# Sigmoid of beta made once; GpSimd compares and VectorE adds in the table look-up

### What is the reference?

```python
xn = layernorm(x)
beta = sigmoid(betas)                                  # one value for each head and column: (1, H, 1, DV)
# attention with a memory, for each head, segment after segment
    att_dot = softmax(causal(q @ k.T / sqrt(128))) @ v
    att_mem = sigma_q @ mem / (sigma_q @ z)            # sigma = elu + 1
    delta = v - sigma_k @ mem / (sigma_k @ z)
    mem, z = mem + sigma_k.T @ delta, z + sigma_k.sum()
    att = beta * att_mem + (1.0 - beta) * att_dot
s = att.reshape(..., H * DV) @ Wo
# FFN whose weights are looked up in a table of 16 values
w = lut[idx]
g = silu(lut_linear(silu(lut_linear(xn, gate)) * lut_linear(xn, up), down))
out = x + s * g
```

### Which lines change?

The sigmoid of all 16x128 betas is made once near the start, on 16 partitions, written to a DRAM tensor, and each turn loads its part of it by broadcast into `beta`. GpSimd's look-up only compares and multiplies; the first value's result is written straight to w_acc, and three hit buffers take the others in rotation. VectorE adds the 15 hits of a turn at places given by two tables. On VectorE, the first sigma of a step moves to the end of the step before; on ScalarE, the first projection bank is emptied ahead of the second attT copy. TensorE's Wo product goes in two halves at other places instead of in four quarters.

```diff
+    sigmoids = nc.dram_tensor("sigmoids", (H, DK), fp32, kind="Internal").ap()
...
-        hit = sb("hit", [P, 2, LW], fp32, attn)
+        hit = sb("hit", [P, 3, LW], fp32, attn)
...
         rstd = att_mem[:, 1, 1, 0:NT]
+        beta_all = att_mem[0:H, 0, 1, :]
         sig_kn = sb("sig_kn", [P, HU, 3, P], fp32, attn)
...
         delta1 = sb("delta1", [P, HU, BPB, V1], fp32, attn)
-        beta_raw = sb("beta_raw", [P, HW], fp32, attn)
         beta = sb("beta", [P, HW], fp32, attn)
...
                       .then_inc(w_loaded[i], 16)
-                sp.dma_start(beta_raw[:, :], betas.rearrange("a h b v -> (a b) (h v)")
+
+            def load_beta(n):
+                sp.dma_start(beta[:, :], sigmoids.rearrange("(a h) v -> a (h v)", a=1)
                              [:, bass.ds(n * HW, HW)].to_broadcast((P, HW))).then_inc(beta_loaded, 16)
...
             load_block(0)
+            sp.dma_start(beta_all[:, :], betas.rearrange("a h b v -> (a b h) v")).then_inc(betas_in, 16)
             load_weights(0)
...
             indices_in(0)
+            sp.wait_ge(beta_r_done, 1)
+            sp.dma_start(sigmoids[:, :], beta_all[:, :]).then_inc(sigmoids_out, 16)
+            sp.wait_ge(sigmoids_out, 16)
+            load_beta(0)
             sp.wait_ge(xnT_done, NB * NC)
...
                 sp.wait_ge(w_lo_done, n * 3)
+                load_weights(n)
+                sp.wait_ge(vb_done, n * 2 * NB)
                 sp.wait_ge(beta_done, n)
-                load_weights(n)
-                sp.wait_ge(acc_done, n * (LUT + 1))
+                load_beta(n)
+                sp.wait_ge(acc_done, n * (LUT - 1))
                 sp.dma_start(looked_f[:, bass.ds((n - 1) * LW, LW)], w_acc[:, :]).then_inc(looked_out, 16)
...
                 indices_in(n)
-            sp.wait_ge(acc_done, NHP * (LUT + 1))
+            sp.wait_ge(acc_done, NHP * (LUT - 1))
             sp.dma_start(looked_f[:, (NHP - 1) * LW:NW], w_acc[:, :]).then_inc(looked_out, 16)
...
                     pool.wait_ge(idx_now_in, n * 16 + 16)
-                    nc.gpsimd.tensor_tensor(w_acc[:, :].bitcast(i32), idx_now[:, :], idx_now[:, :], ALU.subtract)\
-                        .then_inc(acc_done, 1)
-                nc.gpsimd.tensor_scalar(hit[:, k % 2, :], idx_now[:, :], float(k), lut_bc[:, k:k + 1],
-                                        ALU.is_equal, ALU.mult).then_inc(hit_done, 1)
-
-                pool.wait_ge(acc_done, n * (LUT + 1) + k + 1)
-                pool.wait_ge(hit_done, n * LUT + k + 1)
-                nc.gpsimd.tensor_tensor(w_acc[:, :], w_acc[:, :], hit[:, k % 2, :], ALU.add).then_inc(acc_done, 1)
+                elif k > 3:
+                    pool.wait_ge(acc_done, n * (LUT - 1) + k - 3)
+                    pool.wait_ge(hit_done, n * LUT + k)
+                if k == 0 or k > 3:
+                    nc.gpsimd.tensor_tensor(spare[:, 6:7], eps_t[:, :], eps_t[:, :], ALU.subtract)
+                nc.gpsimd.tensor_scalar(hit[:, k % 3, :] if k else w_acc[:, :], idx_now[:, :], float(k),
+                                        lut_bc[:, k:k + 1], ALU.is_equal, ALU.mult).then_inc(hit_done, 1)
...
                 for t in range(NB):
-                    for _ in range((5, 4, 4, 0)[t] if last else 3 if t != NB - 2 else 2):
+                    w, par, more = hp * NB + t + 1, (t + 1) % 2, not (last and t == NB - 1)
+                    for _ in range((2, 3, 3, 3)[t] if last else (2, 2, 2, 3)[t]):
                         look_up(hp, k)
                         k += 1
-                    pool.wait_ge(acc_done, hp * (LUT + 1) + k + 1)
+                    pool.wait_ge(hit_done, hp * LUT + k)
                     if first_turn and t == 0:
...
                         pool.wait_ge(w_lo_done, 3 * hp + 5)
-                    w, par, more = hp * NB + t + 1, (t + 1) % 2, not (last and t == NB - 1)
                     if more:
                         if t == NB - 1:
-                            pool.wait_ge(beta_c_done, hp + 2)
+                            pool.wait_ge(beta_loaded, 16 * hp + 32)
                         first_values(w, par)
                         scaled_values(w, par, 1)
-                    if not (last and t == NB - 1):
+                    if more:
                         look_up(hp, k)
                         k += 1
-                    if more:
                         scaled_values(w, par, 2)
...
                         split_lo(hp + 1, V_)
-                    if t == NB - 1 and not last:
+                    if t and not (last and t == NB - 1):
                         look_up(hp, k)
...
             pool.wait_ge(zeros_set, 8)
-            pool.wait_ge(beta_c_done, 1)
+            pool.wait_ge(beta_loaded, 16)
             first_values(0, 0, first=True)
...
             turn(NHP - 1, last=True)
-            pool.wait_ge(acc_done, NHP * (LUT + 1))
+            pool.wait_ge(acc_done, NHP * (LUT - 1))
             nc.gpsimd.memset(spare[:, 0:1], 0.0).then_inc(pool_over, 1)
...
-            def beta_exp(n):
-                act.wait_ge(beta_loaded, n * 16 + 16)
-                nc.scalar.activation(beta_raw[:, :], beta_raw[:, :], ACT.Exp, scale=-1.0).then_inc(beta_e_done, 1)
-
             for i in range(3):
...
             std(slice(TPB, NT))
+            act.wait_ge(betas_in, 16)
+            nc.scalar.activation(beta_all[:, :], beta_all[:, :], ACT.Exp, scale=-1.0).then_inc(beta_e_done, 1)
...
                     split_hi(hp + 1, V_)
-                    beta_exp(hp + 1)
                 if front:
...
                     attT(0)
-                    attT(1)
                     if front2:
                         fill_out(u + 2, 0, False)
+                    attT(1)
                 else:
...
             softmax_exp(0, 0)
-            beta_exp(0)
             fill_out(1, 0, False)
...
+            def betas_sigmoid():
+                dve.wait_ge(beta_e_done, 1)
+                nc.vector.tensor_scalar(beta_all[:, :], beta_all[:, :], 1.0, None, ALU.add).then_inc(beta_d_done, 1)
+                dve.wait_ge(beta_d_done, 1)
+                nc.vector.reciprocal(beta_all[:, :], beta_all[:, :]).then_inc(beta_r_done, 1)
+
             def moments(t):
...
-            def betas_sum(n):
-
-                dve.wait_ge(beta_e_done, n + 1)
-                nc.vector.tensor_scalar(beta_raw[:, :], beta_raw[:, :], 1.0, None, ALU.add).then_inc(beta_d_done, 1)
-
-            def betas_inverse(n, h):
-
-                dve.wait_ge(beta_d_done, n + 1)
-                cols = slice(h * DK, (h + 1) * DK)
-                done = nc.vector.reciprocal(beta_raw[:, cols], beta_raw[:, cols])
-                if h == HU - 1:
-                    done.then_inc(beta_r_done, 1)
-
-            def betas_copied(n, first=False):
-
-                dve.wait_ge(beta_r_done, n + 1)
-                if not first:
-                    dve.wait_ge(vb_done, 2 * NB * n)
-                nc.vector.tensor_copy(beta[:, :], beta_raw[:, :]).then_inc(beta_c_done, 1)
-
             def betas_ready(n):
...
-                dve.wait_ge(beta_c_done, n + 1)
-                nc.vector.tensor_scalar(beta_1m[:, :], beta_raw[:, :], -1.0, 1.0, ALU.mult, ALU.add).then_inc(beta_done, 1)
+                dve.wait_ge(beta_loaded, n * 16 + 16)
+                nc.vector.tensor_scalar(beta_1m[:, :], beta[:, :], -1.0, 1.0, ALU.mult, ALU.add).then_inc(beta_done, 1)
                 dve.wait_ge(beta_done, n + 1)
...
-            def step(hp, t, last=False):
+            ADDS = (((), (), (), (1,), (2,)), ((), (3,), (4,), (5,), (6,)), ((), (7,), (8,), (9,), (10,)),
+                    ((11,), (12,), (13,), (14,), (15,)))
+            LAST_ADDS = (((), (), (), (1,), (2,)), ((3,), (4,), (5,), (6,), (7,)), ((8,), (9,), (10,), (11,), (12,)),
+                         ((13, 14, 15), (), (), (), ()))
+
+            def step(hp, t, last=False, last_pair=False):
                 u = hp * NB + t
...
-                if front:
-                    sigma(w, 1 - par, 0)
+                def looked_up(slot):
+
+                    for k in (LAST_ADDS if last_pair else ADDS)[t][slot]:
+                        dve.wait_ge(hit_done, hp * LUT + k + 1)
+                        if k > 1:
+                            dve.wait_ge(acc_done, hp * (LUT - 1) + k - 1)
+                        nc.vector.tensor_tensor(w_acc[:, :], w_acc[:, :], hit[:, k % 3, :], ALU.add)\
+                            .then_inc(acc_done, 1)
+
                 other((0, 1))
...
                 other((2,))
+                looked_up(0)
                 applied(1)
                 other((3,))
-                if t == NB - 1 and not last:
-                    betas_copied(hp + 1)
                 pv(0, 0)
+                looked_up(1)
                 mem_add(1)
...
                 pv(0, 1)
+                looked_up(2)
                 mem_add(2)
...
                         softmax_max(w, 0)
+                looked_up(3)
                 if front:
                     softmax_max(w, 1)
```

(33 more changed lines are left out.)

### What did one profiled run look like?

The page is one execution under the profiler, slowest core; times in us unless marked ns, Lnnn a source line. Parts: engine busy times, 40 slices in busy tenths (PEclk is TensorE's granted clock), DMA queues, the critical chain, the costliest instruction groups (busy, mean ns, idle before and its releaser), DMA issues.

```text
span 923.8 us, 19440 instructions
## 1 busy us (share of the span) xinstructions
PE 870.5 (94%) x6130; PEld 793.0 (86%) x6130; DVE 662.8 (72%) x1697; ACT 558.2 (60%) x1290; POOL 638.6 (69%) x463
## 2 busy tenths in 40 slices
PE   4989999999999999999999999999999999889997
PEld 3768989798979898889888888989898988789997
DVE  7887786878677876877687868786778787643323
ACT  4766666667566666766566656675666575633332
POOL 4399959767786777677968597668867799413223
PEclk9999999999999999999999999999999999999999
DMA  7400001000100010001000100001000000000112
GB/s 235 132 1 1 2 23 44 1 0 0 64 1 0 0 64 1 0 0 64 1 0 0 48 17 0 0 10 55 1 0 0 24 1 1 13 24 12 45 45 58
DMA packets 20698, 22.91 MB, mean 25 GB/s; under 512 B 1600, under 2 KB 18336, under 8 KB 20640
## 3 DMA queue, kind: packets, MB, share of 16 engines
q1 hardware_dynamic: 20640, 22.31, 7.8%
HBM read 15.75 MB, written 2.10 MB: 19 GB/s over the span
## 4 chain that ended last, share of the span: by engine, by line
PE 61%; DVE 15%; ACT 11%; issue 9%; POOL 3%; DVEq 0%; DMA 0%; ACTq 0%; POOLq 0%
PE cb L1164 7%; PE pj L998 7%; PE pj L1000 6%; PE pj L999 6%; PE cb L1176 4%; PE sx L999 4%; PE sx L998 4%; PE sx L1000 4%; PE sx L1045 4%; ACT k_raw L458 2%; ACT prob L527 2%; PE tr L1204 2%; DVE delta L854 2%; ACT r_x L517 2%; ACT attT_hi L458 2%
## 5 line engine op out<-in xcount | busy, mean ns | idle before, releaser
L362 POOL TENSOR_SCALAR hit<-idx_now,small 128x544 f32<-128x544 int32 x128 | 284.1, 2220 | 9.4
L367 POOL TENSOR_TENSOR w_acc<-w_acc,hit 128x544 f32<-128x544 f32 x128 | 175.8, 1373 | 13.5 <-POOL hit L362 0.5
L592 ACT ACTIVATE att_mem<-cb,small 64x128 f32<-64x128 f32 x256 | 92.9, 363 | 54.3 <-DVE delta L854 49.7
L998 PE MATMUL pj<-xT_hi,w_hi 128*128 128x512 f32 x256 | 113.1, 442 | 13.1 <-ACT r_x L517 11.3
L376 POOL TENSOR_TENSOR v_first<-v,beta 64x256 f32<-64x256 f32 x64 | 48.9, 765 | 84.3 <-ACT v L458 52.6
L1000 PE MATMUL pj<-xT_hi,w_lo 128*128 128x512 f32 x256 | 101.9, 398 | 0.0
L999 PE MATMUL pj<-xT_lo,w_hi 128*128 128x512 f32 x256 | 101.4, 396 | 0.0
L854 DVE SCALAR_TENSOR_TENSOR delta<-cb,small,vb 64x128 f32<-64x128 f32 x256 | 89.8, 351 | 11.8
L889 DVE TENSOR_TENSOR attT_lo<-tr,attT_hi 128x512 fp32r<-128x512 f32 x64 | 69.6, 1112 | 36.8 <-ACT attT_hi L458 36.8
L527 ACT ACTIVATE prob<-sx,small 128x128 f32<-128x128 f32 x256 | 75.3, 408 | 34.0 <-DVE small L805 34.0
L451 POOL TENSOR_TENSOR hT_lo<-h_f,hT_hi 128x512 fp32r<-128x512 f32 x24 | 32.4, 1353 | 85.2 <-ACT hT_hi L458 85.2
(11 more groups left out here) (146 smaller groups left out, 2585.2 us busy)
## 6 DMA issues: line engine op xcount, KB each, us to landing
idx_now<-looked SPq DMA_DIRECT2D x8, 272.0 KB, 2.4
looked<-w_acc SPq DMA_DIRECT2D x8, 272.0 KB, 2.4
xn<-in_L_attn_x SPq DMA_DIRECT2D x4, 512.0 KB, 8.5
w_raw<-in_L_attn_Wk SPq DMA_DIRECT2D x8, 256.0 KB, 3.2
w_raw<-in_L_attn_Wq SPq DMA_DIRECT2D x8, 256.0 KB, 3.4
w_raw<-in_L_attn_Wv SPq DMA_DIRECT2D x8, 256.0 KB, 3.8
xn<-in_L_attn_Wo SPq DMA_DIRECT2D x1, 2048.0 KB, 9.6
x_in<-in_L_attn_x SPq DMA_DIRECT2D x16, 128.0 KB, 2.6
```

The source lines that it names most:

```text
L362: nc.gpsimd.tensor_scalar(hit[:, k % 2, :], idx_now[:, :], float(k), lut_bc[:, k:k + 1], ALU.is_equal, ALU.mult).then_inc(hit_done, 1)
L367: nc.gpsimd.tensor_tensor(w_acc[:, :], w_acc[:, :], hit[:, k % 2, :], ALU.add).then_inc(acc_done, 1)
L592: done = nc.scalar.activation(att_mem[rows, h, seg - 1, :], cb[h][rows, b * V1:b * V1 + DK], ACT.Copy, scale=r_den[rows, h, b:b + 1])
L998: mm(out_, a_hi, b_hi, start=first, stop=False)
```

### How long did it take before?

| | |
|---|---|
| median of 3 executions | 926.67 us (926.41 to 926.91) |
| the profiled execution: its time, its span | 925.57 us, 923.8 us |
| busy share: TensorE, VectorE, ScalarE, GpSimd | 94%, 72%, 60%, 69% |
| granted TensorE clock, mean | 0.996 of full speed |
| GpSimd compares, 128x544, 128 of them | 284.1 us, 2220 ns each |
| GpSimd adds into w_acc, 128x544, 128 of them | 175.8 us, 1373 ns each |
| VectorE waits for the score banks (L805), 200 to 800 us | 33.6 us, 26 times |
| VectorE waits for attT_hi (L889), 200 to 800 us | 27.1 us, 31 times |

### What was predicted before the run?

The prediction took TensorE to bound the kernel where the change acts, and summed 926.7 - 9 (bank order) - 2 (delta chain) - 2 (first turn) + 4 (memory waits) to about 918 us, range 908 to 929 us.

### Faster or slower?

Slower: a run takes 2.0% more time than it did.

The changed kernel takes 945.93 us (median of 4, 945.13 to 946.75), beside 926.79 us for the kernel before: ratio 1.0204, 95% interval 1.0185 to 1.0222. That is 19.1 us slower, outside the range and on the other side of what was forecast. The profiled execution has a span of 943.3 us.

A forecast was written before the change was run, and what follows sets the result against it.

The forecast's parts named there:

- The step that failed: On VectorE, near 83% busy: most of the 120 moved adds fall into its waits for the score banks and attT_hi.
- TensorE bounds the kernel: Mid-kernel stretch of 100 us: TensorE is busy for 96.8 us, so only its few per cent of idle time can be won.
- forecast near 83% busy: VectorE's busy share after the change, with the adds taken on and 30 us returned.
- Emptying the first projection bank ahead of the second attT copy: Near each step's head: removes most of 11.3 us of TensorE's projection waits for ScalarE's Relu, counted as 9 us.
- An add of 0.78 us, 94 us in all: On VectorE: one 128x544 add takes about 0.78 us, so 120 adds are 94 us.
- 30 us of VectorE's time back: VectorE's operations on two SBUF inputs mostly run at the short time once GpSimd's 175.8 us of adds are gone.
- The shorter chain by delta to att_mem: TensorE's waits for ScalarE's att_mem, which follows VectorE's delta: a shorter chain, worth 2 us.
- The 2 us for GpSimd's path in the first turn: In the first turn, GpSimd's path: worth 2 us more.
- 4 us lost: Adds ahead of mem_add(1) and mem_add(2) delay TensorE's memory; even steps lose a covering Wo quarter: 4 us back.
- The strongest way to slower: Adds ahead of mem_add(1) and mem_add(2) paid by TensorE in a third of 64 places, 17 us: about 935 us.
- The sum: Whole kernel: 926.7 - 9 - 2 - 2 + 4, about 918 us.

### Why was the prediction wrong?

**What made the kernel slower.** The main cause is one late comparison on GpSimd. The change put the last comparison of three steps in four behind GpSimd's multiplications of v by beta, which wait for v or for TensorE to have read the old v_first. VectorE's add of that hit stands ahead of attT_lo, and attT_lo frees the bank that TensorE's next transposes write. Each such step lost about 1.6 us of TensorE (34.7 us in 22 waits, where the kernel before had 0.2 us). With one comparison more made ahead of the multiplications and nothing else altered, the kernel took 913.8 us instead of 945.9: 32.2 us, against a measured loss of 19.1 us beside the kernel before. Without this wait the change would have won 13.2 us. With GpSimd's comparisons left late and only VectorE's waiting add moved behind attT_lo, it took 921.3 us.

**The step that failed** is the statement that most of the adds fall into VectorE's waits for the score banks and for attT_hi. It looked only at when VectorE has time, took it for granted that the hit exists by then, and so put nothing for a wait for hits in the sum. VectorE waited 39.5 us for them. GpSimd was counted only as relieved, 176 us of adds gone, and its share of busy time did fall from 69% to 52%. But its idle time lies where it waits ahead of the multiplications, and a comparison of 2.1 us placed behind them comes after that wait. The profile before had the data. One end of a step in its timeline:

```profile
416.24 1.60 POOL L376 TENSOR_TENSOR v_first<-v,beta 64x256 f32<-64x256 f32 x2 [4.40 <-ACT v L458]
418.00 0.64 POOL L387 TENSOR_TENSOR vb<-v,beta 128x256 f32<-128x256 f32 x1 [0.16 <-POOL v_first L376]
418.73 2.10 POOL L362 TENSOR_SCALAR hit<-idx_now,small 128x544 f32<-128x544 int32 x1
...
422.24 0.74 POOL L387 TENSOR_TENSOR vb<-v,beta 128x256 f32<-128x256 f32 x1
423.08 2.11 POOL L362 TENSOR_SCALAR hit<-idx_now,small 128x544 f32<-128x544 int32 x1
```

```profile
421.53 0.68 DVE L805 TENSOR_REDUCE small<-sx 128x4 f32<-128x512 f32 x1
```

An estimate from these lines: VectorE is through its second maximum 6.0 us after v_first starts, and with one add of 0.78 us ahead of it stands at the add of the last hit after 6.8 us. GpSimd, without its own adds, needs 1.6 + 0.6 + 2.1 + 0.7 + 2.1 = 7.2 us, gaps and small operations not counted. By this estimate the hit comes after VectorE asks for it. The changed kernel measured 8.7 us against 7.0, and a wait of 1.78 us.

**TensorE bounds the kernel, and its few per cent of idle time are what can be won.** Right: TensorE was busy for 96.8 us of a stretch of 100 before, 93.7 us after, and 98.1 us with the comparison in time. VectorE, forecast near 83% busy there, was at 77.9% in the changed kernel, since it waited, and at 83.5% with the comparison in time.

**Emptying the first projection bank ahead of the second attT copy, put at 9 us.** Right in size: TensorE's waits for ScalarE's Relu went from 11.3 us to 0.7, and putting back the old order (with the sigma that goes with it) in the kernel with the comparison in time cost 9.8 us.

**An add of 0.78 us, 94 us in all.** Right: 0.80 us, 96.1 us.

**30 us of VectorE's time back, as GpSimd's adds no longer slow its operations on two SBUF inputs.** Right in size: the four groups of sigma operations (sig_k, and the queries' on 256, 256 and 128 columns) took 122.5 us together instead of 151.4, though the one on 128 columns rose, from 27.7 us to 30.9. The cause holds too: with GpSimd's adds kept and all else new they took 157.6 us. The time of VectorE that came back wasn't a term of the sum.

**The shorter chain by delta to att_mem, 2 us.** The waits for att_mem fell by 3.8 us. The 2 us for GpSimd's path in the first turn weren't isolated.

**4 us lost, as the adds ahead of VectorE's additions to the memory make TensorE's next apply wait.** Right in size, by luck. The waits for mem went from 5.5 us to 8.8, and to 9.9 with the comparison in time. But with the comparison in time, the adds in place and the old order of the first bank they were 5.6 us, as in the kernel before, and with the new order and no add on VectorE 13.5 us. So the waits came with the new order of ScalarE and VectorE, and the adds alone gave none that the profile names. The Wo product in halves, the other reason given, was in the kernel with 5.6 us as well.

**The strongest way to slower** was told as a larger case of these waits for mem, 17 us, and so named the wrong wait: what was paid at the end of the step was not the add but the time for which it stood waiting. Its 935 us is also 918 + 17, which still holds all 9 us of the new bank order, though that was said to return little.

**The sum.** It gave 918 us with nothing for a wait for hits; the kernel without that wait took 913.8. The term that was missing was 32 us.

What stays open: the wins aren't additive (the new order with GpSimd's adds kept won 6.6 us, the old order with the adds moved and the comparison in time 3.4 us, both new 13.2 us), why the new order brings waits for mem wasn't isolated, and the Wo halves and the sigmoid made once were not tried by themselves.

### What carries over to other kernels?

When work is split so that one engine makes a piece and another uses it, write down for each piece the time at which it is ready and the time at which it is asked for, both in program order; a low busy share of the maker says nothing if its free time lies ahead of a wait. In an in-order program, put what depends on nothing ahead of what waits, and the use of a piece that may be late behind whatever frees a bank for the bottleneck. A stall of this kind shows as two rows with like counts, here 24 and 22: the user's wait for the maker, and a new wait of the bottleneck for what stands next in the user's program.

### What did the runs show of the hardware?

VectorE's operations with two SBUF inputs are stretched by GpSimd's multiplications and adds. In the kernel before, sig_k on 384 columns took 0.55 us at 404.79, wholly inside a comparison that ran from 404.21 to 406.31, and 1.20 us at 406.95, where an add of GpSimd ran until 407.74. In the kernel after, the 128 columns of L790 take 0.28 us at 420.93, with no GpSimd operation running, and 0.82 us at 425.43, under v_first:

```profile
420.93 0.28 DVE L790 SCALAR_TENSOR_TENSOR sig<-e_x,r_x 128x128 f32<-128x128 f32 x1
...
425.43 0.82 DVE L790 SCALAR_TENSOR_TENSOR sig<-e_x,r_x 128x128 f32<-128x128 f32 x1
```

GpSimd's compare-and-multiply stretches them too, and there it matters how long the comparison has been running. In the changed kernel with one comparison made earlier, sig_k took 1.03 us where it began 0.09 us into a comparison of 2.12 us, and 0.84 us where it began 0.29 us into one:

```profile
466.20 2.12 POOL L376 TENSOR_SCALAR hit<-idx_now,small 128x544 f32<-128x544 int32 x1
466.29 1.03 DVE L778 SCALAR_TENSOR_TENSOR sig_k<-e_x,r_x 128x384 f32<-128x384 f32 x1
...
489.62 2.12 POOL L376 TENSOR_SCALAR hit<-idx_now,small 128x544 f32<-128x544 int32 x1
489.91 0.84 DVE L778 SCALAR_TENSOR_TENSOR sig_k<-e_x,r_x 128x384 f32<-128x384 f32 x1 [0.40 <-PE sx L1149]
```

The sig_k at 404.79 began 0.58 us into its comparison and took its undisturbed 0.55 us. As an estimate from these three, a comparison of 544 columns holds VectorE back for about its first 0.58 us (0.09 + 1.03 - 0.55 = 0.57 and 0.29 + 0.84 - 0.55 = 0.58). The changed kernel's own adds show it too: one took 1.03 us at 355.92, 0.26 us into a comparison, where most take 0.72.

The Trainium skill, page "SBUF — State Buffer", section "Who interferes with whom", states that a VectorE instruction with two SBUF inputs contends with a GpSimd instruction that reads SBUF, and the page's section "SBUF: two separate sides" that whichever starts first has the shared ports for the whole instruction while the other fully blocks. The adds and the multiplications agree with the trace. The comparison agrees in that it contends, but not for the whole instruction: sig_k ended 1.12 us into a comparison that ran for 2.12, so here the measurement decides.

The other direction exists as well: comparisons stretch from 2.12 us to as much as 2.74 us, as the one at 415.63 in the changed kernel, beside which VectorE's add at 415.75 kept its 0.72 us. An operation of one column on GpSimd took 0.69 us at 430.03 beside 0.19 us at 426.86. There it lay in the late chain.
